# Four reorderings in a state-space, attention and expert kernel: the last attention copy, the second decay, the lead of the score differences, and the waits for output stores

### What does this kernel compute?

```python
x = x + mamba(_gn(x), ...)         # group norm; state-space scan over 32 steps, 256 channels, 16 states
t = to_tokens(x)
t = t + attention(_ln_t(t), ...)   # 8 heads of 16, softmax over 800 keys, projection, relu
t = t + moe(_ln_t(t), ...)         # 8 experts, top 2 chosen per sample from its mean token, final layer norm
```

### What does the change do?

Four pieces, none of which alters what is computed:

- ACT makes decay 1 ahead of the copy of `lnT` instead of behind it.
- ACT copies the last accumulation in step 30, behind the decay of step 31.
- In the max phase the differences go two items ahead of the scores instead of one (on PE and, for the relu, on ACT), and DVE negates the second half of the keys ahead of item 12 instead of item 23.
- POOL's loop in the experts' stage is written out, the waits for both stores at the end of each round are gone, and from the second round on the first add of a sample waits for the store made from the same buffer two samples earlier. Both stores are waited for at the very end.

```diff
-            with nc.gpsimd.Fori(0, B // 2) as n:
+            for n in range(B // 2):
                 for z in range(2):
                     pool.wait_ge(lnf_var[z].sem, lnf_var[z].at(n, 1))
                     rsqrt(norm1["r"][:, 1, :], norm1["r"][:, 0, :]).then_inc(lnf_std[z].sem, 1)
 
                     fin = fin_e[z][:, :, :]
+                    if n > 0:
+                        pool.wait_ge(out_stored[z].sem, out_stored[z].at(n, 0))
                     pool.wait_ge(lnf_ready[z].sem, lnf_ready[z].at(n, 1))
...
-                for z in range(2):
-                    pool.wait_ge(out_stored[z].sem, out_stored[z].at(n, 16))
+            for z in range(2):
+                pool.wait_ge(out_stored[z].sem, out_stored[z].at(B // 2, 0))
...
                 for i in range(NSTEP):
+                    if m is not None and i == 0:
+                        decay(m, 1)
                     if n is not None and i == 0:
                         act.wait_ge(ln1T_up.sem, ln1T_up.at(n, 1))
...
                     if m is not None and i == 0:
-                        for k in range(1, NDA):
+                        for k in range(2, NDA):
                             decay(m, k)
...
-                            for k in ([0, 1] if j == 0 else [j + 1] if j + 1 < NMAX else []):
+                            for k in ([0, 1, 2] if j == 0 else [j + 2] if j + 2 < NMAX else []):
                                 act.wait_ge(diff_up.sem, diff_up.at(n, k + 1))
...
-                            for acc in range(4):
-                                if j == min((acc + 1) * PER_ACC + 2, NUNIT - 1):
+                            for acc in range(3):
+                                if j == (acc + 1) * PER_ACC + 2:
                                     copy_output(acc)
+                        if i == UNIT_TO:
+                            copy_output(3)
...
-                            if j == PER_ACC - 2:
+                            if j == PER_ACC // 2:
                                 negate_keys(1)
...
-                    for k in ([0, 1] if j == 0 else [j + 1] if j + 1 < NMAX else []):
+                    for k in ([0, 1, 2] if j == 0 else [j + 2] if j + 2 < NMAX else []):
                         if k % PER_ACC == 0:
                             pe.wait_ge(k_neg_ready.sem, k_neg_ready.at(n, k // PER_ACC + 1))
```

### What did one profiled run look like?

How to read it: one execution, slowest core, us unless ns; L and a number is a source line. 1 busy time by engine, 2 the same in 40 slices (tenths; PEclk the granted TensorE clock), 3 DMA queues, 4 the chain that set the end, 5 groups by cost and what they waited for, 6 DMA issues and landing times. The chain is left out here.

```text
span 1755.5 us, 22160 instructions
## 1 busy us (share of the span) xinstructions
PE 1222.5 (70%) x7264; PEld 542.3 (31%) x7264; DVE 1355.1 (77%) x2296; ACT 1099.2 (63%) x2025; POOL 702.6 (40%) x399
## 2 busy tenths in 40 slices
PE   4114588858786688668866887678757855884991
PEld 3002332343224222432243224322422222222871
DVE  4897889878988898888889897889888963402575
ACT  4333668776877687767867796669666834663430
POOL 3463336434552456235622662356234630000354
PEclk9557689977997789878987899689968987896996
DMA  2441634055404641464146313722172405003541
GB/s 80 159 140 24 193 59 160 29 183 101 160 29 156 128 148 42 143 141 142 38 147 147 125 55 111 182 76 105 59 179 76 141 1 113 2 1 102 159 130 53
DMA packets 94023, 185.11 MB, mean 105 GB/s; under 512 B 15512, under 2 KB 48564, under 8 KB 93908
## 3 DMA queue, kind: packets, MB, share of 16 engines
q1 hardware_dynamic: 92500, 180.41, 36.0%
q0 software_dynamic: 1408, 3.29, 0.6%
HBM read 146.47 MB, written 36.86 MB: 104 GB/s over the span
## 5 line engine op out<-in xcount | busy, mean ns | idle before, releaser
L1260 DVE TENSOR_TENSOR_SCAN hst<-dA,PS 128x800 f32<-128x800 f32 x256 | 466.1, 1821 | 69.0 <-ACT dA L935 36.7
L992 ACT ACTIVATE probs<-PS 128x400 f32<-128x400 f32 x800 | 343.5, 532 | 61.3 <-PE PS L1559 61.1
L935 ACT ACTIVATE dA<-dt_rep,a_sb 128x775 f32<-128x775 f32 x256 | 243.9, 959 | 89.6 <-DVE hst L1260 64.3
L1559 PE MATMUL PS<-q_stack,k_stack 99*128 99x400 bf16 (+1 forms) x896 | 237.8, 357 | 81.8 <-ACT probs L992 50.7
L982 ACT ACTIVATE probs<-PS 128x400 f32<-128x400 f32 x400 | 200.4, 503 | 127.4 <-PE PS L1526 108.4
L1255 DVE TENSOR_TENSOR PS<-u_rep,b_rep 128x800 f32<-128x800 f32 x256 | 267.7, 1046 | 15.2 <-DMA u_rep<-u_dram 3.2
L1280 DVE CUSTOM_DVE_ANT_0 probs<-PS,probs 128x400 f32<-128x400 f32 x400 | 219.7, 573 | 39.6 <-issue 29.0
L794 POOL TENSOR_TENSOR sp_l<-hst,c_rep 128x800 f32<-128x800 f32 x72 | 135.5, 1882 | 203.8 <-DVE PS L1255 203.7
L1544 PE MATMUL PS<-probs,v_ext 128*32 128x400 f32 (+1 forms) x1792 | 203.7, 532 | 5.6 <-ACT probs L992 5.6
L1525 PE MATMUL PS<-k_stack,q_stack 96*128 96x400 bf16 (+1 forms) x448 | 150.2, 371 | 52.6 <-DVE k_neg L1239 50.1
L727 POOL TENSOR_TENSOR norm_r<-norm_r,neg_half 100x8 f32<-100x8 f32 x24 | 41.5, 1729 | 353.6 <-DVE norm_r L1050 336.0
(11 more groups left out here) (225 smaller groups left out, 2092.8 us busy)
## 6 DMA issues: line engine op xcount, KB each, us to landing
b_rep<-b_dram SPq DMA_DIRECT2D x64, 400.0 KB, 4.3
c_rep<-c_dram SPq DMA_DIRECT2D x64, 400.0 KB, 4.0
dt_rep<-dt_dram SPq DMA_DIRECT2D x64, 400.0 KB, 6.4
u_rep<-u_dram SPq DMA_DIRECT2D x64, 400.0 KB, 6.5
q_stack<-parts_dram SPq DMA_DIRECT2D x96, 100.0 KB, 5.3
k_stack<-parts_dram SPq DMA_DIRECT2D x96, 100.0 KB, 7.0
dt_dram<-dt_sb SPq DMA_DIRECT2D x16, 400.0 KB, 3.5
u_dram<-sp_l SPq DMA_DIRECT2D x16, 400.0 KB, 3.8
```

What stands on the lines that cost most here:

```text
L935: nc.scalar.activation(dA[:, i % NDA, :].rearrange("p (j t) -> p j t", t=T)[:, :, 1:T], dt_rep[:, gi, :].rearrange("p (j t) -> p j t", t=T ...
L992: nc.scalar.activation(probs[:, j % NPROB, :], bank(4 + j % 3, HALF), ACT.Exp, scale=ATT_SCALE).then_inc(probs_ready.sem, 1)
L1260: nc.vector.tensor_tensor_scan(hst[:, i % 2, :], dA[:, i % NDA, :], dbu, 0.0, ALU.mult, ALU.add).then_inc(scan_done.sem, 1)
L1559: last = nc.tensor.matmul(bank(4 + j % 3, HALF)[strip], k_stack[:, h, kt * P:kt * P + strip.stop - strip.start], q_stack[:, h, q0:q0 + HAL ...
```

### How long did it take before?

| | |
|---|---|
| runs | 1754.35, 1756.01, 1761.04 us; median 1756.01 |
| profiled execution, its own time | 1757.21 us |
| span of its trace, first to last instruction | 1755.5 us |
| mean granted TensorE clock | 0.84 of full speed |
| HBM traffic | 104 GB/s over the span |

### What did the forecast say?

No engine's total was taken to bound the kernel; each stage's last-ending wait was. Terms 13.3 + 0 + 2.5 + 15.4 = 31.2 off 1757.2 give 1726.0, for the median 1724.8, stated as 1725; range 1708 to 1739.

### Did it help?

The edit saved 1.5% of the run time.

The changed kernel takes 1729.88 us, median of 4 runs (1725.55 to 1736.03), beside 1755.38 of the kernel before in the same comparison: a ratio of 0.985, with a 95% interval of 0.981 to 0.989. It was run once more later, in five runs: 1726.95 us (1720.65 to 1735.32), ratio 0.984 (0.982 to 0.986). So it is 26 to 31 us faster; the forecast was 31, at 1725. The profiled execution took 1732.35 us with a span of 1730.6.

The account below looks back on a forecast made before the run.

Parts of the forecast that it names:

- decay 1: Turn's start: it fits ACT's idle gap before the copy; scan 1 and followers come 1.9 us earlier, 13.3 gained.
- max phase: Three small terms on PE and DVE in eight turns, together 2.5 us gained, bounds -4 and +6.
- experts' stage: Without POOL's store waits, PE's pace of 12.4 us a sample holds to the end: 15.4 us gained.
- last copy: End of the unit phase: scan 31 ends earlier, but DVE still waits for PE's transposes, so nothing gained.
- term (b): Max phase head: third difference delays first scores 0.7 to 0.8 us, mostly covered by the scan; 2.9 us lost.
- Term (a): Max phase, item 24: its 0.55 us wait goes with the earlier negation, 4.4 us gained over 8 turns.
- Term (c): Max phase, last item: the difference is already there, 0.1 us in each of 8 turns, 0.8 gained.
- The 0.7 of handovers: Experts' stage: 0.7 us taken off a 16.1 us gain for handovers that PE's pace does not show.
- The port rule: Experts' stage: DVE and GpSimd lock a shared port; collisions at all six samples would leave a gain of about 4.
- the dip: Max phase: PE's granted clock still falls to 0.50 after the pause between items 24 and 25, pause 2.6 us.
- the first rival: Part of the gain is swallowed, half of decay 1's term or 11 of the stage's: 1733 to 1737, 13%.
- The slower rival: Max phase: a longer PE pause keeps the clock low to the phase's end, 56 us more: 1781, 4%.

Follow-up runs that it names:

- experiment 3: The kernel before with only decay 1 moved ahead of the copy of the transposes: 1747.38 us, ratio 0.9954.
- changed_again: The changed kernel itself run once more, nothing altered: 1726.95 us.
- experiment 4: The kernel before with only the max phase's two edits, differences two ahead and the negation at item 12: 1761.16 us, ratio 1.002.
- the parts 1, 2, 3 and 6: The kernel before with only: experts' part, 1736.21 us; POOL's loop written out, waits kept, 1750.96; decay 1 moved, 1747.38; last output copy moved, 1759.40.
- experiments 8 to 11: In order: pause_filled, head_filled_too, filled_lead_two, and head_filled_too with five unread matmuls added ahead of difference 3, 1701.56 us.
- head_filled_too: pause_filled plus unread matmuls (40, in the last turn 120) in PE's wait for the negated keys ahead of the max phase: 1717.37 us, ratio 0.976.
- pause_filled: The changed kernel with differences one ahead again, plus ten unread matmuls on PE ahead of difference 28 in seven turns: 1713.79 us, ratio 0.973.
- filled_lead_two: head_filled_too with differences two ahead, the pause's filling now ahead of difference 29: 1704.77 us, ratio 0.970.

### Why was the prediction right?

The total came out, 1725 against 1729.9 and 1727.0. Two of the four terms did and one was near; the max phase was wrong in sign and by 8.4 us, which is more than all that was missing. That the second series lies the full 31 us below the kernel before is in part luck: in its profiled execution the max phases happened to sum to 5.6 us less than in that of the first series.

| term | forecast | in the trace | alone, by the medians |
|---|---|---|---|
| decay 1 | -13.3 | -13.0 | -8.9 |
| last copy | 0 | -0.1 | +1.0 |
| max phase | -2.5 | +5.9 | +4.9 |
| experts' stage | -15.4 | -17.0, and -0.7 ahead of and behind these roots | -20.1 |
| sum | -31.2 | -24.9 (spans) | -23.1 |

- **Decay 1: right**, gap, slack and follow-on, with the reservation of experiment 3: alone, the runs give 9 and not 13.
- **Last copy: right**, by the one reading of who waits last: DVE stands behind PE's transposes there, not behind its scan (2.49 us of wait instead of 0.19).
- **The max phase, term (b): wrong, in size and so in the sum's sign.** I put the delay of the first scores at 0.7 to 0.8 us, as it is, and then said "most of that is covered; I take 0.3". The scan covers item 0 alone (0.15 us late in seven turns). But the kernel before has its scores 0 and 1 both done when the scan ends and runs two items in a row; from then on PE paces DVE at its half clock, 1.0 us an item against 0.58, and passes on the whole delay. Cover for the first item isn't cover while the late engine sets the pace. Eight times 0.78 are 6.2 lost instead of 2.9. Term (a) was 0.45 a turn instead of 0.55. Term (c) gave nothing: the wait of 0.16 us stands one item earlier, and one of 0.10 has come at the last item. That is 5 of the 8.4 us of difference. The other 3 are of the size by which the clock moves the sum: the three traces with both edits are 0.3, 5.9 and 9.0 us above the kernel before (changed_again, the changed kernel, experiment 4), while the kernels without an edit in this phase (the parts 1, 2, 3 and 6) sum to between 323.3 and 325.5 us.
- **The experts' stage: right in its cause, 1.6 too small in size.** PE's pace of 12.4 holds for five gaps. The last one is 11.5, so the six are 73.4 and not 74.3: the last sample's second layer has no first layer ahead of it, and POOL's own work sets the pace there (its last root follows the issue of a store without a wait). The 0.7 of handovers that I took off don't exist. That part of the cause is the loop and not the wait (4.0 of 17.0) I had not seen: the 0.74 to 0.90 us ahead of each issue are in the trace of before, and I counted them as POOL's work.
- **The port rule** that spoke against it (the Trainium skill, "SBUF — State Buffer", section "SBUF: two separate sides") was rightly given little weight for the new pace: one collision in eight samples, 1.98 us instead of 0.17, at the last. It costs nothing, since DVE's result is there 0.65 us before POOL, busy with the issue of a store, takes it. My reading of the kernel before was wrong, though: "0.17 elsewhere" holds for three samples, and five collide. There too the 1.9 us are hidden, behind POOL's own work or its wait for the stores.
- **The clock.** That the dip would stay was right. That a longer lead makes the pause longer (2.6) was wrong: it is 2.15. That this is because difference 29 waits for its relu before it is argued and not shown.
- **What the rivals were worth.** None came about. Half of decay 1's term lost would have given 1731.5, and not the 1733 at which the first rival starts. The slower rival, half clock to the end of the phase, didn't come, and experiments 8 to 11 show the lever it turned on, PE's pauses, at work in the good direction.

### What carries over to other kernels?

When an instruction is put ahead of another on an engine, ask whether that engine is the one that sets the pace just behind it: if so the delay is passed on in full, whatever covers the first consumer. Read a stage's clock before judging a lead: two differences ahead cost 8 us while PE was at half clock. Once it ran at full they were 13 us better, 9 of them in the phases, and that by shortening a wait of PE, since one difference ahead with that wait filled was as fast. And where PE idles for one to two microseconds ahead of a stage that it paces, a few matmuls that nothing reads, into a bank that is about to be overwritten, can be worth as much as the reordering of real work: three such fillings gave 17 us, though the second alone lost 4.

### What did the runs show of the hardware?

- In the kernel before, a wait of PE of 2.13 to 2.15 us that began at full clock was followed by half clock in all seven turns; in head_filled_too one of 1.21 us was in four turns of seven, those in which PE had also waited 1.44 us or more shortly before. Waits of 0.43 to 0.45 us (pause_filled, its pause) and 0.61 us (filled_lead_two, the head) were in none of seven each, the latter also where a wait of 1.99 us lay shortly ahead of it. By the record of the granted clock the dips behind such waits last 3.4 to 6.8 us in all the kernels run here.
- Matmuls whose result nothing reads count as work for the clock: with 40 of 128 columns in PE's wait it was at full at the start of the phase in seven turns of seven, and in pause_filled, without them, in none. There it had risen shortly before in three turns, and had fallen again by the start of the phase. More of PE's work meant less time.
- The issue of a store by POOL comes 0.74 to 0.90 us behind the add inside its register loop and 0.30 to 0.32 us with the loop written out, in eight samples each.
